# Blocks that end without GpSimd's drain, and a routing group of four tiles cut into two

### What is the reference?

```python
for l in range(4):                                   # cut
    x = x + tanh(g_xattn[l]) * xattn_l(layernorm(x), ctx)
    h = layernorm(x)
    logits = h @ Wg_l                                # 2048 x 8
    top_logits, top_idx = top_k(logits, 2)
    w = softmax(top_logits)                          # layer 3: softmax over all 8, then top 2
    x = x + tanh(g_ffn[l]) * sum(w[e] * (silu(h @ w0[e]) * (h @ w1[e])) @ wo[e] for e in top_idx)
    # layer 3 also adds the shared expert inside the gate
```

### Which lines change?

Every block is built so that GpSimd's drain is left out of its end. The third routing group, four tiles from tile 8, becomes two groups of two tiles, and the sends of tiles 8 to 12 are begun earlier. `send` waits for the slots in the expert block too, for values that are reached by then.

```diff
-ROUTE = ((0, 4), (4, 4), (8, 4), (12, 1), (13, 1), (14, 1), (15, 1))
-SENDS = {4: (0, 1), 5: (2, 3), 8: (4, 5), 9: (6, 7), 12: (8, 9), 13: (10, 11, 12), 14: (13,), 15: (14,)}
+ROUTE = ((0, 4), (4, 4), (8, 2), (10, 2), (12, 1), (13, 1), (14, 1), (15, 1))
+SENDS = {4: (0, 1), 5: (2, 3), 8: (4, 5), 9: (6, 7), 10: (8,), 11: (9,), 12: (10, 11), 13: (12,), 14: (13,), 15: (14,)}
...
-        with nc.Block() as block:
+        with nc.Block(no_gpsimd_drain=True) as block:
...
-        def send(pool, t, layer, kept=None):
-
-            if kept:
-                k = [k for k, (o, n) in enumerate(ROUTE) if o <= t < o + n][0]
-                pool.wait_ge(kept.sem, kept.at(t + 1))
-                pool.wait_ge(slots_made.sem, slots_made.at(k + 1))
+        def send(pool, t, layer, kept, upto=None):
+
+            k = [k for k, (o, n) in enumerate(ROUTE) if o <= t < o + n][0]
+            pool.wait_ge(kept.sem, kept.at(t + 1 if upto is None else upto))
+            pool.wait_ge(slots_made.sem, slots_made.at(k + 1 if upto is None else upto))
...
-                        send(pool, T - 1, layer)
+                        send(pool, T - 1, layer, saved if layer in (0, 3) else norm_out.done, 0)
```

### What does the profiler show before the change?

How to read it: one execution, slowest core, us unless ns; L and a number is a source line. 1 busy time by engine, 2 the same in 40 slices (tenths; PEclk the granted TensorE clock), 3 DMA queues, 4 the chain that set the end, 5 groups by cost and what they waited for, 6 DMA issues and landing times. The chain is left out here.

```text
span 1872.8 us, 28208 instructions
## 1 busy us (share of the span) xinstructions
PE 1484.0 (79%) x7967; PEld 985.7 (53%) x7967; DVE 958.9 (51%) x2680; ACT 515.6 (28%) x1307; POOL 530.3 (28%) x715
## 2 busy tenths in 40 slices
PE   4988678268888888499997453995888888849999
PEld 3677456145555555266664232653566555635556
DVE  3767532367767775221111754222677777732235
ACT  1111023034444444122221000332333323213322
POOL 1233400556657652200001673001112223210033
PEclk9978789579989998699998555997788877859999
DMA  7977734233333321311112321235001001003322
GB/s 233 329 243 243 254 102 119 73 100 96 95 98 104 106 97 49 107 43 46 46 46 96 115 71 56 85 92 186 23 18 32 29 29 32 34 29 85 96 82 82
DMA packets 149526, 182.62 MB, mean 98 GB/s; under 512 B 16322, under 2 KB 133282, under 8 KB 149218
## 3 DMA queue, kind: packets, MB, share of 16 engines
q1 hardware_dynamic: 77604, 90.62, 15.9%
q10 hardware_dynamic: 59488, 56.64, 8.8%
q0 software_dynamic: 12288, 33.57, 5.6%
HBM read 99.24 MB, written 81.53 MB: 97 GB/s over the span
## 5 line engine op out<-in xcount | busy, mean ns | idle before, releaser
L2125 PE MATMUL ps<-ffn_w,work 128*128 (+1 forms) x908 | 338.7, 506 | 9.1 <-DVE work L2237 3.4
L2242 DVE TENSOR_TENSOR work<-work,ps 128x176 f32<-128x176 f32 (+3 forms) x172 | 72.7, 423 | 314.7 <-ACT work L2171 314.7
L271 PE MATMUL ps<-ident,work 128*128 128x128 f32 x472 | 106.6, 311 | 143.2 <-DMA work<-slot_x 61.3
L2125 PEld LDWEIGHTS ps<-ffn_w,work 128*128 128x128 f32 x908 | 163.4, 195 | 105.5 <-issue 76.8
L2144 PE MATMUL ps<-ffn_w,work 128*128 (+3 forms) x798 | 216.3, 390 | 2.2 <-ACT work L2181 1.4
L1050 ACT ACTIVATE ffn_w<-ps 128x512 f32<-128x512 f32 x256 | 147.4, 598 | 182.8 <-PE ps L951 165.4
L1141 DVE TENSOR_REDUCE work<-ps 128x4 f32<-128x1024 f32 (+1 forms) x160 | 156.6, 997 | 52.9 <-PE ps L938 51.4
L271 PEld LDWEIGHTS ps<-ident,work 128*128 128x128 f32 x472 | 58.9, 152 | 199.4 <-issue 164.2
L2171 ACT ACTIVATE work<-ps 128x176 f32<-128x176 f32 (+3 forms) x172 | 66.2, 385 | 351.8 <-PE ps L2125 323.1
L263 POOL TENSOR_TENSOR work<-work,half 128x1 f32<-128x1 f32 x96 | 54.4, 566 | 353.4 <-DVE work L252 353.0
L1959 POOL DMA_INDIRECT slot_x<-xn,slots x128 | 128.0, 1000 | 88.7 <-DVE slots L1932 33.6
(11 more groups left out here) (234 smaller groups left out, 2547.9 us busy)
## 6 DMA issues: line engine op xcount, KB each, us to landing
work<-slot_x SPq DMA_DIRECT2D x156, 128.0 KB, 2.3
slot_y<-work ACTq DMA_DIRECT2D x156, 128.0 KB, 2.5
slot_x<-work ACTq DMA_DIRECT2D x17, 1024.0 KB, 6.7
slot_y<-work ACTq DMA_DIRECT2D x17, 1024.0 KB, 9.4
work<-qk_parts SPq DMA_DIRECT2D x96, 96.0 KB
work<-qk_parts SPq DMA_DIRECT2D x32, 288.0 KB
ffn_w<-in_up SPq DMA_DIRECT2D x16, 512.0 KB, 4.2
ffn_w<-in_down SPq DMA_DIRECT2D x56, 128.0 KB, 5.4
```

Of the source, the lines that this page charges most:

```text
L271: mm = nc.tensor.transpose(ps[:, bank, at + k * P:at + (k + 1) * P], src[:, k * P:(k + 1) * P], ident[:])
L2125: mm = nc.tensor.matmul(ps[:, bank, 0:n], xT[u][:, k, :], w, start=(k == 0), stop=(k == KC - 1))
L2242: nc.vector.tensor_tensor(silu[u], silu[u], up_part(u), ALU.mult).then_inc(h_ready.sem, 1)
```

### How long did it take before?

| | profiled execution before |
|---|---|
| its own time | 1874.63 us |
| span | 1872.8 us |
| TensorE busy | 1484.0 us (79%) |
| VectorE busy | 958.9 us (51%) |
| GpSimd busy | 530.3 us (28%) |
| mean granted TensorE clock | 0.841 of full speed |

### Did it help?

The kernel now needs 1.4% less time.

The changed kernel takes 1845.40 us, the median of four runs (1844.21 to 1850.37), beside 1869.74 us for the kernel before in four runs (1866.24 to 1871.32). The ratio is given as 0.9858, with a 95% interval of 0.9824 to 0.9892; the quotient of the two medians is 0.9870 and lies inside it. The profiled execution of the changed kernel took 1844.21 us, with a span of 1842.4 us; busy times hardly moved (TensorE 1480.4 us, VectorE 966.8 us, GpSimd 532.0 us). What shrank is time spent waiting.

A forecast was written before the change was run, and what follows sets the result against it. At the four borders nothing is bound by arithmetic; engines stand at the barrier until GpSimd's drain ends. 24.3 us gained there less 4 us for the extra groups makes about 20 us: 1848 us, range 1838 to 1859.

The forecast's parts named there:

- the border term: Four attention-to-expert borders: without GpSimd's drain, VectorE's 26.75 us idle falls to 2.4 us, a gain of 24.3 us.
- the 4 us for the groups: Four layers: one more routing group costs about 2 us of VectorE instructions each, partly saved; charged 1 us a layer.
- The strongest way to a slower kernel: Borders: drain is real transfer-queue work delaying the last scatters, no gain, extra group costs 2 us a layer: 1876 us; slower 0.03.
- The backlog of scatters: First and third border: GpSimd issues scatters 4.4 and 3.1 us after the last slots; earlier sends should clear that.
- about 5 us of issue: Last three attention steps: the earlier sends take two tiles' sends out, about 5 us, so the backlog should vanish.
- the 2.4 that I had left for them: Four borders: 0.6 us each left for VectorE's short drain and the barrier itself, 2.4 us in all.

### Why was the prediction right?

The prediction was 1848 us, with a range of 1838 to 1859; measured were 1845.4 us. It added two terms: 24.3 us less at the four borders between an attention block and its expert block, and 4 us more for one further routing group in each layer.

**The cause is GpSimd's drain at the end of the four attention blocks.** Before the change every engine stood at the block's barrier until this drain was through: VectorE, done with its last slots, sat idle for 7.40, 5.71, 8.43 and 5.21 us. After it the idle times are 0.40, 0.39, 0.39 and 0.67 us. From the last slots to the first slot load the four borders took 47.96 us before and 22.86 us after, 25.1 us less, where the prediction had 24.3. With the drains left out alone, and the old groups and sends, the ratio to the kernel before was 0.9878 (0.9847 to 0.9910), beside 0.9858 (0.9824 to 0.9892) for the whole change. With the groups and sends alone it was 0.9952 (0.9926 to 0.9979). (The medians before and after the change also differ by 24.3 us. That the figure is the same as the border term is chance, since the 4 us for the groups would have to come off.)

**The drain's work did not come back.** The strongest way to a slower kernel was that the drain's time is work of the transfer queue that the last tile's scatters would then have to stand behind. They don't: the first slot load starts 2.49 us after the second of these scatters at the second border, with the drain and without; at the other three it is 2.82, 2.23 and 2.25 us with it and 2.53, 2.26 and 2.27 us without. (The Trainium skill, "Perfetto Trace Analysis", section "DMA Instruction — SWDGE (GPSIMD)", says that the end of such a record is the end of making the descriptors, not of moving the data. The trace agrees: the load that waits for the data starts 2.49 us after the record's end.)

**What the drain does instead** shows in its tail, the time from GpSimd's last other instruction to the drain's end (in the setup blocks, the whole drain). It grew with the number of indirect DMAs that the block had issued, whichever kernel it was:

| indirect DMAs in the block | 0 (setup) | 2 (expert block) | 6 (the same, two more tiles sent there) | 26 (layer 0, two tiles fewer) | 30 (layer 0) | 32 (shared block, gathers) | 58 (layers 1 to 3, two tiles fewer) | 62 (layers 1 to 3) |
|---|---|---|---|---|---|---|---|---|
| tail, us | 0.04 | 1.6 | 1.7 | 2.6 | 2.7 | 3.2 | 4.8 | 5.1 to 5.6 |

With two tiles' sends moved out of the attention block it still lasted 4.8 us in the last layer, over 22 us after the last scatter had been issued, and 4.8 us in layer 2 of the same run, right behind a scatter. It is thus no wait for transfers in flight; it looks like work of about 0.06 us for each indirect DMA on top of some 1.4 us, an estimate by (5.1 - 1.6) / 60 from the columns for 2 and 62, which gives 3.2 us for 30 where 2.7 were measured. What that work is, no run shows.

**The backlog of scatters: worth what was said, but in another place.** The prediction held that at the first and third border the drain alone would not bring the whole idle time back, because GpSimd was still issuing scatters 4.4 and 3.1 us after the last slots, and that the earlier sends would clear that. The size was near: with the drains out alone the borders gave 19.3 us, with both parts 25.1 us, so 5.8 us came with the earlier sends, where the prediction spoke of about 5 us of issue; with the drains in, the groups and sends alone gave 7.5 us there. The place was wrong. The barrier does not wait for scatters that GpSimd has been handed: with the drains out alone VectorE went on after 0.40 us, at 224.7, while the attention block's scatters ran until 228.7. What waits is the last tile's own two scatters, behind the others, and through them the first load, which came 9.47 and 7.86 us after the last slots instead of 5.83 and 5.57.

**The extra routing group: the 4 us charged, 1 us a layer for VectorE's short instructions, did not come that way.** VectorE did get about 2 us more to do in a layer, as the prediction held (1.4, 0.4, 4.2 and 1.9 us more busy time in the four attention stages), but the third stage, which got most of it, did not become longer. The first attention stage pays nearly all that shows: 231.1 us with the two small groups and no drain and 230.8 us with them and the drain, beside 227.3, 224.3 and 226.8 us in three runs without them, so 3.5 to 6.8 us. The third stage was 1.2 to 1.8 us shorter with them (129.9 and 129.6 us, beside 131.4, 131.1 and 131.1 us). Why is not shown: fewer sends in GpSimd's queue in the last steps is one reason at hand, but the run that moved two tiles' sends out of the block also has fewer there, and took 131.1 us. The other two stages show nothing beyond the scatter of the runs: the fourth took 381.5 us in both runs with the small groups, and 382.5, 384.7 and 388.1 us without (to within 0.2 us). The small groups and the earlier sends were not run apart, so what is said here of the groups holds for the two together.

In the first stage and the fourth the length goes with the granted TensorE clock, whatever the groups. The five first stages had a mean clock of 0.91 of full speed (224.3 us), 0.89 (226.8, 227.3 and 230.8 us) and 0.88 (231.1 us); the fourth ones 0.78 (381.5 us, twice), 0.77 (382.5 and 384.7 us) and 0.76 (388.1 us). Part of the first stage's price is such a stretch of lower clock. The windows of 4 us show it (window and its length, busy time of TensorE, its weight loads, VectorE, ScalarE and GpSimd, then the granted clock, the DMA share and GB/s). Kernel before:

```profile
184.00:188.00 4.00, 4.00 (x38) 3.67 (x35) 3.12 (x5) 0.00 (x0) 2.65 (x4) 1.00 1.08 385
188.00:192.00 4.00, 3.06 (x13) 1.72 (x11) 3.23 (x8) 1.50 (x5) 2.78 (x3) 1.00 1.04 353
192.00:196.00 4.00, 3.75 (x30) 3.37 (x31) 2.75 (x21) 0.00 (x0) 0.96 (x2) 1.00 1.02 340
...
204.00:208.00 4.00, 4.00 (x15) 3.21 (x14) 3.13 (x10) 0.00 (x0) 0.00 (x0) 0.50 1.02 340
```

The changed kernel, two of the same windows and one further on:

```profile
188.00:192.00 4.00, 4.00 (x20) 4.00 (x21) 2.13 (x3) 0.00 (x0) 3.08 (x4) 0.50 1.02 342
192.00:196.00 4.00, 4.00 (x15) 2.96 (x15) 1.56 (x3) 0.42 (x1) 0.27 (x1) 0.71 1.00 333
...
208.00:212.00 4.00, 4.00 (x17) 3.51 (x16) 3.69 (x17) 0.00 (x0) 2.41 (x3) 0.50 1.00 341
```

Two of TensorE's groups of matmuls in that stretch, from the timelines of the kernel before and of the changed one:

```profile
184.43 2.00 PE L442 MATMUL ps<-work 128*128 128x64 f32 x16
186.26 2.00 PE L411 MATMUL ps<-work,att_w 128*128 128x128 f32 x16
...
187.16 3.40 PE L442 MATMUL ps<-work 128*128 128x64 f32 x16
190.35 3.73 PE L411 MATMUL ps<-work,att_w 128*128 128x128 f32 x16
```

Between 188 and 192 the granted clock stands at 0.50, which is the lower of the two levels, 1.2 GHz; in the 4 us before, TensorE had been busy for 3.54 us. The two groups of matmuls take 3.40 and 3.73 us, where each took 2.00 us at the full level before: 3.1 us, in which TensorE has no idle time, and from the start of the first of them to the next router matmul it is 10.81 us beside 7.82. The run with the groups alone has the same stretch at the same place. It is one more stretch, not a moved one: the later one, at 204 in the kernel before, is at 208 in the changed kernel. In the two profiles the changed kernel was already 2.7 us behind at the first of these groups, lost 3.0 us here and won 1.9 us back by the last slots, which makes the 3.8 us of the stage. That the extra group brings this stretch was not tried by itself. Both runs with the small groups have it and the three without have not; but such stretches also come and go with the groups unchanged: from 64 to 72 us, four of the five runs fall to the lower level, and the one with the drains out alone does not.

**What the forecast undershot.** It was 20 us in sum, and 24.3 were measured, well inside the range. The border term measured 25.1 instead of 24.3 us, because VectorE's waits came to 1.85 us in all and not to the 2.4 that I had left for them. The extra group cost about 2.3 us net between the two profiles in the stages where it shows (3.8 lost in the first, 1.5 won in the third) instead of 4. That makes 2.5 of the 4.3 us; the rest stays open. The second attention stage was 7.2 us shorter in the changed kernel's profile (432.7 beside 439.9 us), with TensorE busy for 330.0 instead of 335.5 us in it and a granted clock of 0.84 instead of 0.83. On the other chip it took 445.3, 446.0 and 445.8 us with the drains out alone, the groups alone and neither (but two tiles' sends moved), at 0.81, 0.83 and 0.82, so that stage is not explained by either part taken alone; the two together were not run there.

### What carries over to other kernels?

Where a program is cut into blocks, read the drains in the engines' sequencers at each block's end, and the idle time that the barrier ends on an engine that is already done; that idle time is the price. Here nearly all of it came back (24.9 of 26.75 us). The next block does not need the drain to find its data, because it waits on a semaphore for the scatters that it reads. A drain is worth removing only where it ends last: those of the expert blocks ended long before their blocks did (the first at 239.1 us, with the block's end at 331.5 us), and without them these stages moved by 0.5 us in all. When a barrier goes, look at the queue behind it next: the scatters that GpSimd still had to issue no longer held the barrier, but they held the first load of the next stage, and only sending tiles earlier took them off the path.

### What did the runs show of the hardware?

- GpSimd's drain took 0.04 us in blocks without indirect DMAs and left a tail of 1.6 us after 2 of them, 2.7 us after 30 and 5.1 to 5.6 us after 62; after 58 it was 4.8 us, both right behind a scatter and when the last one had been issued over 22 us earlier.
- Without the drain GpSimd passes a barrier while its own scatters are still running: at the first border, with the old sends, VectorE went on at 224.7 us, the attention block's scatters ended at 228.7 us and the last tile's, issued behind them, at 231.2 us.
- Scatters follow each other on GpSimd at 1.27 us (224.66, 225.93 and 227.20 us in the changed kernel's first border), 0.96 us of it busy and 0.30 us issue, so one tile's two scatters hold its queue for 2.5 us.
